# Weighted values with the operands exchanged, and the convolution moved between scores and transposes

## The edit

In `landmarks`, `weighted` loads 64 columns of values and moves 128 columns of exponentials; both halves `hh` go into one bank, into different partitions, alternating. The result stands transposed, so VectorE copies it to `avt` and TensorE transposes it back (`upright`) behind the third product of the slot. VectorE's averages come behind `less(part, j, 2)`. Parts of the waits change with it.

In `attention` the order of a batch on TensorE becomes: landmark product, scores, value projection, convolution, transposes, query projection, output product (every second batch), `n2`. Before it was: landmark product, scores, transposes, output product, `n2`, convolution, query projection, value projection. The order of ScalarE and VectorE follows, the convolution's result `vc` is held twice, and the loop body holds four batches in place of two.

```diff
                 def weighted(n):
                     pe.wait_ge(s.vt_sb, 2 * n + 2)
-                    for hh in range(2):
-                        pe.wait_ge(s.et_sb, 4 * (n + 1) + 2 * hh + 2)
-                        for j in range(TT):
-                            mm = pe.matmul(S[hh][:, 0:C], t.e3t[:, hh, j, :], t.vt[:, j, C * hh:C * hh + C], start=(j == 0), stop=(j == TT - 1))
-                        mm.then_inc(s.av_ps, 1)
+                    pe.wait_ge(s.et_sb, 4 * (n + 1) + 4)
+                    for j in range(TT):
+                        for hh in range(2):
+                            mm = pe.matmul(S[0][C * hh:C * hh + C, 0:P], t.vt[:, j, C * hh:C * hh + C], t.e3t[:, hh, j, :],
+                                           start=(j == 0), stop=(j == TT - 1))
+                    mm.then_inc(s.av_ps, 1)
+
+                def upright(n, last):
+                    pe.wait_ge(s.av, 2 * n + 3)
+                    if not last:
+                        pe.wait_ge(s.k_sb, 2 * n + 4)
+                    pe.matmul(V[1][:, 0:P], t.avt[:, :], a.ident[:, :], start=True, stop=True, is_transpose=True).then_inc(s.av_ps, 1)
...
                     weighted(n)
                     product(part, j, 2)
+                    upright(n, last)
...
-                def averages(n, hh):
...
+                def weighted_out(n):
+                    link = Chain(dve, s.dve, LINKS + 2 * n)
+                    dve.wait_ge(s.e3, 2 * n + 2)
+                    link(dve.reciprocal(t.r3[:, :], t.s3[:, :]))
+                    dve.wait_ge(s.av_ps, 2 * n + 3)
+                    dve.tensor_copy(t.avt[:, :], S[0][:, 0:P]).then_inc(s.av, 1)
+
+                def averages(n):
+                    link = Chain(dve, s.dve, LINKS + 2 * n + 1)
+                    o = a.av[:, n, :, :] if isinstance(n, int) else a.av[:, bass.ds(n, 1), :, :].squeeze(1)
+                    dve.wait_ge(s.av_ps, 2 * n + 4)
+                    for hh in range(2):
+                        own = slice(C * hh, C * hh + C)
+                        ins = dve.scalar_tensor_tensor(out=o[:, hh, :], in0=V[1][:, own], scalar=t.r3[:, hh:hh + 1],
+                                                       in1=a.pairmask[:, hh, own], op0=ALU.mult, op1=ALU.mult)
+                    link(ins)
+                    dve.tensor_tensor(o, o, a.bvmask[:, :, :].rearrange("p e (a c) -> p (e a) c", a=2)[:, ::3, :], ALU.add).then_inc(s.av, 1)
...
-                    averages(n, 0)
-                    averages(n, 1)
+                    weighted_out(n)
                     less(part, j, 2)
+                    averages(n)
...
-USES = [("mt", "v"), ("sim1", "v"), ("sim1", "v"), ("sim1", "v"), ("sim1", "v"), ("a1t", "a"), ("a1t", "a"), ("a1t", "a"), ("a1t", "a"),
-        ("out", "v"), ("out", "v"), ("n2", "v"), ("res", "v"), ("res", "v"), ("q", "a"), ("q", "a"), ("v", "a"), ("v", "a")]
+USES = [("mt", "v"), ("sim1", "v"), ("sim1", "v"), ("sim1", "v"), ("sim1", "v"), ("v", "a"), ("v", "a"), ("res", "v"), ("res", "v"),
+        ("a1t", "a"), ("a1t", "a"), ("a1t", "a"), ("a1t", "a"), ("q", "a"), ("q", "a"), ("out", "v"), ("out", "v"), ("n2", "v")]
...
# VectorE, attention, behind the four scores
                     softmax1(0)
                     softmax1(1)
+                    softmax1(2)
+                    k = use("res")
+                    filled(dve, p, k + 1)
+                    dve.transpose(t.vc[:, par, h, :]..., pair(k)...).then_inc(s.av, 4 if first or h == 1 else 2)
+                    if not last:
+                        value_blocks(p)
+                    softmax1(3)
                     if h == 0 and not first:
                         outputs(p, bb - 1)
                     k = use("n2")
...
# ScalarE, attention
-                    exps(p, 0, h)
-                    exps(p, 1, h)
...
+                    for u in range(3):
+                        exps(p, u, h)
+                    if not last:
+                        value_out(p, 4 if first else 0)
                     exps(p, 3, h)
                     if not first:
+                        for u in range(4):
+                            weights(p, u, 1 - h, 4 if last and u == 3 else 0)
                     if not last:
+                        query_out(p, 2 if isinstance(n, int) and n == B - 2 else 0)
```

More of the change, by code:

```diff
@@ L1010, in landmarks @@
             xs=([P, 2, L], F16), k=([P, L], F32), vt=([P, TT, P], F32), q3=([P, H, LM], F32), e3=([P, 2, L], F32),
-            e3t=([P, 2, TT, P], F32), m3=([P, 2], F32), s3=([P, 2], F32), r3=([P, 2], F32)))
+            e3t=([P, 2, TT, P], F32), avt=([P, P], F32), m3=([P, 2], F32), s3=([P, 2], F32), r3=([P, 2], F32)))
         s = sems(nc, ctx, "lm", "pool prod lk qb sim sub dve tops scale pe step passed passed_pool wide "
@@ L1171, in values @@
                         pe.wait_ge(s.k_sb, 2 * n + e + 1)
+                        if e == 1:
+                            pe.wait_ge(s.av, 2 * n + 2)
                         for j in range(4):
@@ L1182, in sim3 @@
                     pe.wait_ge(s.et_sb, 4 * (n + 1))
-                    pe.wait_ge(s.av, 2 * (n + 1))
+                    pe.wait_ge(s.av, 2 * n + 1)
                     for e in range(2):
@@ L1361, in attention @@
         t = alloc(nc, ctx, "at", dict(
-            xs=([P, L], F16), q=([P, L], F32), v=([P, L + Q], F32), vc=([P, 2, L], F32), vb=([P, Q, L // Q + 1], F32),
+            xs=([P, L], F16), q=([P, L], F32), v=([P, L + Q], F32), vc=([P, 2, 2, L], F32), vb=([P, Q, L // Q + 1], F32),
             kb=([P, H, LM], F32), e1=([P, 2, 4, 2 * H, LM], F32), a1t=([P, 2, 2, L], F32), avb=([P, 4, C], F32),
@@ L1378, in emptied @@
             eng.wait_ge(free[USES[k][1]], p * PER[USES[k][1]] + ORDER[k])
-        AHEAD = {"p": use("q"), "a": 4, "v": PER["v"]}
+        AHEAD = {"p": use("v"), "a": 0, "v": PER["v"]}
         with nc.Block() as block:
@@ L1408, in project, with transposes @@
                         mm.then_inc(s.ps, 1 + skip * e)
-                def transposes(p, n, h):
+                def transposes(p, n, h, skip=0):
                     for u in range(4):
@@ L1419, in transposes, with outputs @@
                                 mm = pe.matmul(o[:, c:c + P], src, a.ident[:, :], start=True, stop=True, is_transpose=True)
-                        mm.then_inc(s.ps, 3 if h == 0 and u == 3 else 1)
-                def outputs(p):
-                    emptied(pe, p - 1, use("res", 1))
+                        mm.then_inc(s.ps, 1 + skip if u == 3 else 1)
+                def outputs(p, par):
+                    emptied(pe, p - 1, use("n2"))
                     for e in range(2):
@@ L1433, in outputs, with batch @@
                         for g in range(2):
-                            mm = pe.matmul(o[C * g:C * g + C, :], a.wout[:, g, C * g:C * g + C], t.vc[:, g, tok], start=False, stop=True)
+                            mm = pe.matmul(o[C * g:C * g + C, :], a.wout[:, g, C * g:C * g + C], t.vc[:, par, g, tok], start=False, stop=True)
                         mm.then_inc(s.ps, 1)
-                def batch(bb, h, first, last):
+                def batch(bb, h, first, last, par):
                     n = bb * 2 + h
@@ L1450, in batch @@
                         o = begin(p, use("sim1", u))
+                        if u == 2 and h == 0 and not first:
+                            emptied(pe, n, use("a1t", 1))
                         for j in range(2):
@@ L1454, in batch @@
                                            t.kb[:, :, :].rearrange("p h m -> p (h m)"), start=True, stop=True)
[L1455 to L1461, removed]
+                        mm.then_inc(s.ps, 3 if last and u == 3 else 1)
+                    if not last:
+                        pe.wait_ge(s.xs, n + 2)
+                        project(p, "v")
+                    pe.wait_ge(s.vbl, n + 1)
+                    for e in range(2):
+                        src = t.vb[:, DH * e:DH * e + DH, :]
+                        o = begin(p, use("res", e)).rearrange("p (i k) -> p i k", i=DH)
+                        pe.matmul(o, a.taps[:, e, 1, :], src[:, :, :-1], start=True, stop=False)
+                        pe.matmul(o, a.taps[:, e, 0, :], src[:, :, 1:], start=False, stop=True).then_inc(s.ps, 5 if first and e == 1 else 1)
+                    if not first:
+                        transposes(p, n - 1, 1 - h, 4 if last else 0)
+                    if not last:
+                        project(p, "q", 2 if first or h == 1 else 0)
+                    if h == 0 and not first:
+                        outputs(p, 1 - par)
                     o = begin(p, use("n2"))
@@ L1466, in batch, with query_out @@
                                        a.wout[:, h, C * h:C * h + C], start=True, stop=True)
[L1467 to L1477, removed]
+                    mm.then_inc(s.ps, 10 if last else 1)
                 pe.sem_inc(s.ps, AHEAD["p"])
                 pe.wait_ge(s.xs, 1)
[L1481 to L1489, removed]
+                project(0, "v", 6)
```

(66 more changed lines are left out.)

## What the kernel has to compute

```python
q_l = q.reshape(b, h, m, l, dh).mean(axis=3)
k_l = k.reshape(b, h, m, l, dh).mean(axis=3)
a1 = softmax(einsum('bhid,bhjd->bhij', q, k_l))
a2 = softmax(einsum('bhid,bhjd->bhij', q_l, k_l))
a3 = softmax(einsum('bhid,bhjd->bhij', q_l, k))
a2_inv = moore_penrose_pinv(a2)                 # 6 iterations
out = a1 @ a2_inv @ (a3 @ v)
res = conv over the sequence of v, 33 taps, one filter per head
out = (out + res) @ w_out + b_out
return x + out
```

## The kernel as it stood

| what | value |
|---|---|
| median of 3 runs | 4464.02 us (4463.25 to 4472.85) |
| the profiled execution's own time, its span | 4459.41 us, 4457.9 us |
| TensorE matmul busy | 3666.9 us, 82% of the span |
| VectorE, ScalarE, GpSimd busy | 2419.5, 1851.8, 656.4 us |
| TensorE in `landmarks`, 2700 to 2800 us | 96.13 of 100 us busy, granted clock 1.00 |
| TensorE in `attention`, 3200 to 3300 us | 86.66 of 100 us busy, granted clock 1.00 |
| VectorE in the same two stretches | 56.67 and 77.22 us busy |

### Profiler output for the unedited kernel

The page is one execution under the profiler, slowest core; times in us unless marked ns, Lnnn a source line. Parts: engine busy times, 40 slices in busy tenths (PEclk is TensorE's granted clock), DMA queues, the critical chain, the costliest instruction groups (busy, mean ns, idle before and its releaser), DMA issues. The chain is left out here.

```text
span 4457.9 us, 105195 instructions
## 1 busy us (share of the span) xinstructions
PE 3666.9 (82%) x42878; PEld 1937.3 (43%) x42878; DVE 2419.5 (54%) x3201; ACT 1851.8 (42%) x3379; POOL 656.4 (15%) x845
## 2 busy tenths in 40 slices
PE   0399999999999999999994579999888887555554
PEld 0144444444444444444441268887545553233332
DVE  6356666656666666666543865554777774211211
ACT  0234544444444544444432425444444444333332
POOL 0111111111111111111101212212434430000000
PEclk9799999999999999999996779999999999555555
DMA  6523332323332323333304200000000000000000
GB/s 119 110 69 85 76 72 72 89 70 82 79 75 72 90 70 74 77 76 81 84 10 86 75 2 3 3 3 3 15 14 19 14 14 1 0 19 0 19 19 19
DMA packets 95254, 218.39 MB, mean 49 GB/s; under 512 B 38844, under 2 KB 47172, under 8 KB 94884
## 3 DMA queue, kind: packets, MB, share of 16 engines
q1 hardware_dynamic: 65379, 124.35, 12.0%
q0 software_dynamic: 29504, 88.48, 8.1%
HBM read 49.06 MB, written 25.37 MB: 17 GB/s over the span
## 5 line engine op out<-in xcount | busy, mean ns | idle before, releaser
L450 PE MATMUL ps<-conv_hi,cw_glu_hi 128*128 128x512 f16 x2048 | 779.6, 381 | 4.8 <-DVE conv_lo L681 4.8
L451 PE MATMUL ps<-conv_lo,cw_glu_hi 128*128 128x512 f16 x2048 | 777.5, 380 | 0.0
L452 PE MATMUL ps<-conv_hi,cw_glu_lo 128*128 128x512 f16 x2048 | 777.1, 379 | 0.0
L1854 PE MATMUL ps<-rn_yx,fw_vw 128*32 128x32 f32 x4096 | 331.4, 252 | 298.5 <-ACT rn_yx L1866 296.3
L691 DVE SCALAR_TENSOR_TENSOR conv_th<-ps,cw_bglu,conv_th 128x512 f32<-128x512 f32 x256 | 192.2, 751 | 432.4 <-PE ps L452 431.2
L379 POOL DMA_DIRECT2D conv_zb<-conv_zt x384 | 193.4, 510 | 1488.9 <-PE ps L435 872.6
L1854 PEld LDWEIGHTS ps<-rn_yx,fw_vw 128*32 128x32 f32 x4096 | 193.5, 141 | 436.5 <-ACT rn_yx L1866 434.1
L1866 ACT ACTIVATE rn_yx<-ps 64x32 f32<-64x32 f32 x1024 | 194.6, 190 | 433.7 <-PE ps L1854 433.7
L450 PEld LDWEIGHTS ps<-conv_hi,cw_glu_hi 128*128 128x128 f16 x2048 | 200.2, 98 | 344.6 <-DVE conv_sv L695 62.9
L435 PE MATMUL ps<-conv_zb,cw_toep 64*32 64x64 f32 x8192 | 284.0, 218 | 74.0 <-DMA conv_za<-conv_zt 64.4
L435 PEld LDWEIGHTS ps<-conv_zb,cw_toep 64*32 64x32 f32 x8192 | 243.6, 106 | 183.0 <-issue 183.0
(11 more groups left out here) (342 smaller groups left out, 6482.5 us busy)
## 6 DMA issues: line engine op xcount, KB each, us to landing
conv_za<-conv_zt SPq DMA_DIRECT2D x128, 264.0 KB, 4.4
conv_zb<-conv_zt POOLq DMA_DIRECT2D x128, 264.0 KB, 4.8
conv_za<-conv_zt SPq DMA_DIRECT2D x256, 131.9 KB, 5.4
conv_zb<-conv_zt POOLq DMA_DIRECT2D x256, 131.9 KB, 5.5
prep_xall<-in_x_dram SPq DMA_DIRECT2D x8, 1024.0 KB, 29.7
conv_xin<-in_x_dram SPq DMA_DIRECT2D x32, 256.0 KB, 3.4
conv_xo<-in_x_dram POOLq DMA_DIRECT2D x64, 128.0 KB, 2.7
conv_tokens<-conv_xo POOLq DMA_DIRECT2D x64, 128.0 KB, 2.5
```

Of the source, the lines that this page charges most:

```text
L450: pe.matmul(o, w.glu_hi[:, k, col], t.hi[:, par, k, tok], start=(k == 0), stop=False)
L451: pe.matmul(o, w.glu_hi[:, k, col], t.lo[:, par, k, tok], start=False, stop=False)
L452: mm = pe.matmul(o, w.glu_lo[:, k, col], t.hi[:, par, k, tok], start=False, stop=(k == CH - 1))
L1854: mm = pe.matmul(ps[k:k + Q, n % 8, 0:B], f.vw[:, k:k + Q], t.yx[:, n, :], start=True, stop=True)
```

## A guess before measuring

TensorE was taken as what the others wait for in both changed stages. From 4464 us, 40 us for landmarks and 40 us for attention were subtracted, giving 4384 us, between 4350 and 4424 us.

## Timing with the edit

Faster: a run takes 2.2% less time than it did.

The changed kernel takes 4367.07 us (median of 4 runs, 4362.92 to 4371.47), the kernel before 4468.44 us beside it. The ratio is 0.9777, with a 95% interval of 0.9755 to 0.9799: faster by 90 to 109 us. One of the four runs of the kernel before took 6253.76 us, in a slower state, and the ratio leaves it out. The profiled execution took 4371.12 us, its span is 4369.6 us.

What follows compares the result with a forecast made beforehand.

Steps and rivals of the forecast that it cites:

- its two terms: Landmarks and attention stages: 40 us saved in each, taken from 4464 us.
- the two column halves run side by side, 32 instructions of 62 ns: Weighted values in landmarks: alternating column halves overlap, 32 x 62 ns = 2.0 us in place of 3.7 us, 1.7 us saved.
- net 1.25 us in each of 32 slots of landmarks, 40 us: Landmarks: 1.7 us saved per slot, less about 0.15 us of transpose and 0.3 us of wait; 40 us over 32 slots.
- The transpose of the result: Landmarks, TensorE: transposing the weighted values back costs about 0.15 us a slot.
- The holding up of the row maxima by VectorE's averages: Landmarks: averages moved behind the last product hold up the next row maxima a little; no size given.
- both halves now wait for the last ScalarE copy, 0.3 us a slot: Landmarks, in front of the weighted values: both halves need the last ScalarE copy, a wait of about 0.3 us.
- of 53.7 us of idle time in attention, 40 us net are gained: Attention: value projection and convolution fill most of TensorE's 53.7 us of idle time in 480 us; 40 us net gained.
- new waits at the query projection, about 1 us, and at the value projection: Attention: query projection waits about 1 us for VectorE's convolution transpose; value projection needs GpSimd's low half of the next input.
- The way to slower: New attention waits reach some 3 us in each of 32 batches, landmarks gain nothing: about 4505 us; slower had chance 0.04.

## Afterwards

### Why the prediction was right in its total, and where its two terms were wrong

The forecast was 4384 us, between 4350 and 4424 us, faster with a chance of 0.93; 4367.07 us were measured. It was put together from 40 us in each of the two stages. The landmarks part brought 16 us in the traces (23 us in timed runs with that part alone, interval 16 to 32), the attention part 76 us. The two terms missed by 24 us one way and 36 us the other, so that the total fell so close is in part luck.

**The main cause** is the attention part: there TensorE waited for VectorE's subtracted scores and for ScalarE's copies, and work that needs neither now stands in both gaps. Its stage took 559.9 us before and 484.3 us after, 75.6 of the 92 us. TensorE's idle time in it fell from 75.0 to 27.2 us. At granted clock 1.00 on both sides, two batches took 34.06 us before and 30.11 us after, which makes 63 of the 75.6 us; 7.5 us more come from a stretch at a lower clock in the trace before, whose cause is not shown. With the new `landmarks` and the old `attention` the kernel took 4441.87 us. With only the convolution put back behind the transposes (and half of its result left out) it took 4408.99 us against 4367.07 us, so the convolution's place is worth about half of the gain; the other half was not taken apart further.

**Step: the two column halves run side by side, 32 instructions of 62 ns.** Right: 62 ns each were measured, and 105 ns with the two halves one after the other, which made the kernel 41.7 us slower. The Trainium skill, TensorEngine Tiling (Array Packing), section When to Use Tiling, names this exchange: where the moving side has 64 columns or fewer, swap stationary and moving operands and tile by columns; its section Key Properties says that different tiles can load weights and multiply in parallel. The traces agree, with 105 against 62 ns.

**Step: net 1.25 us in each of 32 slots of landmarks, 40 us.** This is the step that failed; the stage gained 16.3 us. The saving on the weighted values was sized rightly: 1.7 us a slot, 54 us in all, were forecast, and their busy time fell from 117.9 to 62.9 us. Slots without a disturbance shrank from 15.1 us to 13.9 or 14.0 us. What came back was sized too small. The transpose of the result was put at 0.15 us and took 0.33 us, 10.2 us in all where 4.8 us were forecast. The holding up of the row maxima by VectorE's averages was named and called "a little", and the sum holds nothing for it. This is where most of the failure that could be traced lies: TensorE waited 16.1 us in front of the weighted values for ScalarE's copies, where the sum had 0.3 us a slot, 9.6 us. TensorE's other groups took 7.3 us more busy time, and its other idle time grew by 5.1 us.

In the kernel before, the averages' two adds took 0.22 us each. In the kernel after, their one add took 0.29 us in 16 slots, and 1.24 to 1.83 us in the other 16, because it began beside GpSimd's widening (its product that prepares the next step of the pseudo-inverse), and that same VectorE operation behind the last product starts the widening. Once the shorter weighted values took the slack out of the slot, a delay of VectorE's maxima ran through exponentials, transposes and copies into TensorE. With the add alone moved to a point where VectorE waits anyway, that wait fell from 16.1 to 5.4 us and the stage from 468.6 us to 460.7 us (4362.62 us for the kernel, not separated from 4367.07 us by the timed runs). So the collision explains 5 to 8 of the missing 24 us, and the transpose back another 5 us. The rest, 10 to 13 us, is not settled. The pauses of TensorE inside its own runs of 32x32 products, which have no shown cause, are only 3.6 us of it (14.0 us in the kernel after, 10.4 us before).

**Step: both halves now wait for the last ScalarE copy, 0.3 us a slot.** With that wait kept and the VectorE add moved, 5.4 us in all were left, 0.17 us a slot, so it costs at most about half of its term.

**Step: of 53.7 us of idle time in attention, 40 us net are gained.** The mechanism was right, the term was mis-sized, for two reasons. First, the 53.7 us were read from 480 us of a stage of 560 us, and without the 10.0 us in front of one smaller group; the whole stage held 75.0 us of idle time. Second, TensorE's busy time fell by another 28.2 us with nearly the same matmuls. Of this 12.4 us are in the transposes, which before came in short bursts: transposes issued four at a time showed 0.65 us busy for 4, while 16 in one run took 1.91 us, and their group fell from 74.7 to 62.3 us. Another 13.2 us are in the convolution, 144.0 us before and 130.8 us after, whose products took a mean of 664 and 627 ns in the two groups before and 592 ns after. About 11 us of this are the clock and not the order: with the granted clock at 1.00, from 3401 to 3650 us, the two groups before took 612 and 592 ns. The granted clock was 0.76 in the 20 us from 3321 us on in the trace before, where TensorE's busy time includes products at half the clock, and 0.97 over the stage against 0.99 after. The prediction had no term for the clock.

**Step: new waits at the query projection, about 1 us, and at the value projection.** Both are there, but smaller: 10.0 us in the whole stage for VectorE's convolution transpose, 0.56 us in the batches that show it on TensorE, and 12.1 us for GpSimd's low half.

**The way to slower** that was named, both new waits at 3 us a batch and column halves that do not overlap, happened in neither part: the two waits came to 22.1 us in all, and the halves ran side by side.

### What to carry to other kernels

Count the idle time of the bottleneck engine over the whole stage, and add what its short bursts cost: filling gaps took 75.6 us out of a stage with 75.0 us of idle time, although 27.2 us of idle time stayed. Before crediting an order with such a gain, compare single batches at the same granted clock: here that leaves 63 us. When work in front of a chain (here maxima, exponentials, transposes, copies) is moved, look at what the other engines do at that very moment, since an operation measured at 0.3 us in one place may take 1.8 us in the next. Independent work placed in a gap also feeds the engines behind it earlier; ask for both when choosing what to put there.

### What the runs showed of the hardware that was not expected

VectorE's add of two SBUF tensors, 128x128 f32, took 0.29 us alone and 1.80 to 1.87 us when it began soon after the start of a GpSimd operation on two SBUF tensors, and it ended about 0.15 us after GpSimd's. Where it began 0.80 us behind GpSimd's start it took 1.24 us and ended 0.14 us after it. The other way round GpSimd's was the longer: when VectorE's subtraction of two SBUF tensors (1.22 us) began at 2695.92 us, 0.15 us ahead, GpSimd's took 2.83 us and not 1.90 us. VectorE operations with one input from PSUM did not stretch in the same stage: the averages' first step stayed between 0.242 and 0.284 us, and the step of the pseudo-inverse that subtracts a product in PSUM from a scaled unit matrix between 0.643 and 0.691 us, also where it ran wholly beside GpSimd's (0.65 us at 2709.36 us, GpSimd from 2708.68 to 2710.57 us). The Trainium skill, GPSIMD Engine Reference, section Specifications, says that GpSimd shares its SBUF interfaces with VectorE and contends with VectorE instructions that have two SBUF inputs; the traces agree, by that factor of six.

With the add moved, TensorE stood still for 2.44 us inside a run of 32x32 products with no releaser shown; in the kernel after such a pause took up to 1.7 us, and the granted clock was 0.50 in the 5 us from 2795 us on, behind a pause of 1.84 us. That clock is the lower of its two levels, 1.2 GHz.
